# Attention heads scaled ahead of a joint output projection of 128 rows

**Profile.** The page is one execution under the profiler, slowest core; times in us unless marked ns, Lnnn a source line. Parts: engine busy times, 40 slices in busy tenths (PEclk is TensorE's granted clock), DMA queues, the critical chain, the costliest instruction groups (busy, mean ns, idle before and its releaser), DMA issues.

```text
span 657.3 us, 15042 instructions
## 1 busy us (share of the span) xinstructions
PE 624.2 (95%) x5338; PEld 510.9 (78%) x5338; DVE 476.6 (73%) x1556; ACT 414.2 (63%) x889; POOL 121.7 (19%) x237
## 2 busy tenths in 40 slices
PE   4899999999999999999999999999999899999975
PEld 2688888867888887688888858888888467999962
DVE  3788776779787766988776688877678755677734
ACT  4776665688665666876655687656566421677743
POOL 4000000002000000000000000000002576588850
PEclk9899999999999999999999999999999999999997
DMA  6559991039996000999700050000006831333324
GB/s 141 125 118 161 152 151 29 2 89 180 165 162 86 2 1 19 113 4 4 3 1 1 2 129 1 1 1 1 2 1 201 219 55 45 90 94 88 86 88 141
DMA packets 112922, 48.58 MB, mean 74 GB/s; under 512 B 53712, under 2 KB 106192, under 8 KB 112848
## 3 DMA queue, kind: packets, MB, share of 16 engines
q1 hardware_dynamic: 110288, 42.34, 45.7%
q0 software_dynamic: 2560, 5.28, 2.3%
HBM read 14.78 MB, written 24.43 MB: 60 GB/s over the span
## 4 chain that ended last, share of the span: by engine, by line
PE 66%; POOL 12%; DVE 9%; issue 7%; DMA 3%; ACT 2%; SPq 1%; POOLq 0%; ACTq 0%; DVEq 0%
PE ps_o L1232 19%; PE ps_t L1119 18%; PE ps_s L1201 13%; PE ps_s L1203 10%; POOL y_rows L578 5%; POOL x_sorted L562 5%; PE ps_o L1242 4%; DVE k_l L781 3%; DVE q_hl L781 2%; POOL row_all L569 2%; PE ps_s L1127 1%; ACT k_h L597 1%; DMA act_s<-y_rows 1%; PE ps_s L1130 1%; DMA wr_sb<-in_L_ffn_Wg 1%
## 5 line engine op out<-in xcount | busy, mean ns | idle before, releaser
L1119 PE MATMUL ps_t<-ident,probs 128*128 128x128 f32 x1104 | 173.8, 275 | 12.3 <-ACT probs L609 11.8
L1119 PEld LDWEIGHTS ps_t<-ident,probs 128*128 128x128 f32 x1104 | 135.1, 141 | 49.2 <-issue 12.0
L637 ACT ACTIVATE probs<-probs,nmax 128x128 f32<-128x128 f32 (+15 forms) x128 | 153.6, 1200 | 21.3 <-DVE nmax L926 13.1
L935 DVE COPY probsT<-ps_t 128x512 f32<-128x512 f32 (+3 forms) x160 | 91.2, 570 | 98.9 <-PE ps_t L1119 97.8
L648 ACT ACTIVATE probsT<-ps_t 128x512 f32<-128x512 f32 (+3 forms) x160 | 89.7, 561 | 98.6 <-PE ps_t L1119 97.5
L1201 PE MATMUL ps_s<-k_h,q_hl 128*128 128x512 f32 (+3 forms) x320 | 142.4, 448 | 0.5 <-DMA k_l<-k_l 0.5
L1232 PE MATMUL ps_o<-probsT,v_sb 128*64 128x128 f32 x2176 | 139.8, 277 | 0.0
L1232 PEld LDWEIGHTS ps_o<-probsT,v_sb 128*64 128x64 f32 x2176 | 116.8, 137 | 18.1 <-issue 14.5
L921 DVE TENSOR_SCALAR_CACHE_REDUCE probs<-ps_s 128x512 f32<-128x512 f32 x192 | 128.3, 686 | 1.0 <-PE ps_t L1119 0.3
L1203 PE MATMUL ps_s<-k_l,q_hl 128*128 128x512 f32 (+3 forms) x320 | 116.9, 366 | 0.0
L530 POOL TENSOR_TENSOR rden<-rsum,gate 128x2 f32<-128x2 f32 x64 | 12.6, 197 | 401.6 <-ACT probs L637 386.5
(11 more groups left out here) (166 smaller groups left out, 711.2 us busy)
## 6 DMA issues: line engine op xcount, KB each, us to landing
x_sorted<-zeros SPq DMA_DIRECT2D x68, 258.0 KB, 9.5
k_h<-k_h SPq DMA_DIRECT2D x32, 128.0 KB, 2.3
k_l<-k_l SPq DMA_DIRECT2D x32, 128.0 KB, 2.3
w_all<-in_L_ffn_W SPq DMA_DIRECT2D x2, 2048.0 KB, 11.3
xg<-x_sorted SPq DMA_DIRECT2D x48, 65.0 KB, 1.8
act_s<-y_rows SPq DMA_DIRECT2D x3, 512.0 KB, 6.2
x_acc<-in_L_attn_tokens SPq DMA_DIRECT2D x4, 256.0 KB, 3.8
y_rows<-y_sb,row_all POOLq DMA_INDIRECT x48, 2.3
```

The source lines that it names most:

```text
L637: nc.scalar.activation(probs[s % 2][h][:, 0:w], probs[s % 2][h][:, 0:w], ACT.Exp, bias=nmax[:, row], scale=-1.0, accum_out=rsum[:, row]).t ...
L935: nc.vector.tensor_copy(probsT[s % 2][h][:, c * BT:c * BT + w // P, :].rearrange("p n i -> p (n i)"), ps_t[1][:, 0:w]).then_inc(moved1, 1)
L1119: return nc.tensor.transpose(dst, src, ident[:, :])
```

**Starting point.**

| | before |
|---|---|
| time, median of 3 | 657.73 us |
| profiled execution, its own time | 659.04 us |
| its span | 657.3 us |
| TensorE (PE) busy | 624.2 us, 95% |
| VectorE (DVE) busy | 476.6 us, 73% |
| ScalarE (ACT) busy | 414.2 us, 63% |
| GpSimd (POOL) busy | 121.7 us, 19% |
| mean granted clock of TensorE | 0.988 |
| chain that ended last | PE 66%, POOL 12%, DVE 9%, issue 7% |

**Task.**

```python
t = tokens * rsqrt(mean(tokens * tokens, -1) + eps) * rms_w
gates = sigmoid(t @ w_gates)                      # one for each token and head
score = einsum('bhie,bhje->bhij', q, k) * scale   # causal
attn = softmax(score, axis=-1)
out = einsum('bhij,bhje->bhie', attn, v) * gates
pred_values = einsum('bhne,hed->bnd', out, wo)
x = layernorm(x + pred_values)
x = layernorm(x + ffn(x))
```

**Patch.** The sigmoid gate itself is now made at the start (a reciprocal of 128x128 on VectorE). For each tile GpSimd takes the row sum to the power -1, multiplies it by the gate, broadcast to 64 columns for each head, and writes a 128x128 tile, `rden_b`. TensorE transposes it into a free quarter of `ps_o` behind the product with V. ScalarE then copies the 128x128 output of both heads at once, VectorE multiplies it in place by the transposed factor (a new unit, "scale"), one matmul of 128 contraction rows gives the sum of both heads, and VectorE adds it to `x_acc` in one instruction. VectorE's reciprocal for each tile and the memsets of `outT` are gone.

```diff
--- before.py
+++ after.py
@@ -87,11 +87,11 @@
         cut = n // 2 if n > 2 else 0
         return [(a, b) for a, b in ((0, cut), (cut, n)) if b > a]
 
-    PLACE = {"scores": -0.15, "turn": 1.0, "times_v": 0.77, "times_wo": 0.6, "project": 0.0}
+    PLACE = {"scores": -0.15, "turn": 1.0, "times_v": 0.77, "times_wo": 0.6, "project": 0.0, "scale": 1.0}
     ACT_LAG = {"scores": 0.1, "turn": -0.3, "times_v": -0.15, "project": -0.3}
     DVE_LAG = {"turn": -0.2, "times_v": -0.4, "times_wo": 0.2}
 
-    def pair_units(last, lag):
+    def pair_units(last, lag, scaled=False):
 
         placed = []
         for s in range(NT + 3):
@@ -102,6 +102,8 @@
                 stages.append([("turn", s - 1, h, c, w) for h in range(2) for c, w in chunks[s - 1]])
             if 2 <= s < NT + 2:
                 stages.append([("times_v", s - 2, 0, c, w) for c, w in pv_groups(s - 2)])
+                if scaled:
+                    stages.append([("scale", s - 2, 0, 0, 0)])
             if s >= 3:
                 stages.append([("times_wo", s - 3, 0, 0, 0)])
             if not last:
@@ -139,10 +141,11 @@
                  ending(pair_units(True, ACT_LAG),
                         [wo12, pv13, t14b, t15a, wo13, pv14, t15b, wo14, pv15, wo15, unit("turn_x", c=n0),
                          unit("turn_x", c=n1)])]
-    DVE_UNITS = [pair_units(False, DVE_LAG),
-                 ending(ahead(pair_units(True, DVE_LAG), unit("times_wo", 10), unit("stats", c=n0)),
-                        [wo12, unit("stats", c=n1), unit("norm", c=n0), t14b, pv14, wo13, t15a, t15b, pv15,
-                         unit("norm", c=n1), wo14, unit("stats", c=n2), wo15, unit("stats", c=n3)])]
+    sc13, sc14, sc15 = (unit("scale", s) for s in range(NT - 3, NT))
+    DVE_UNITS = [pair_units(False, DVE_LAG, True),
+                 ending(ahead(pair_units(True, DVE_LAG, True), unit("times_wo", 10), unit("stats", c=n0)),
+                        [wo12, unit("stats", c=n1), sc13, unit("norm", c=n0), t14b, pv14, wo13, t15a, t15b, pv15, sc14,
+                         sc15, unit("norm", c=n1), wo14, unit("stats", c=n2), wo15, unit("stats", c=n3)])]
     long_rows = {x: n for n, x in enumerate((s, h) for s in range(NT) if len(chunks[s]) > 1 for h in range(2))}
     ROWS = len(long_rows)
 
@@ -214,12 +217,14 @@
         xn = probs[0][0][:, :].rearrange("p (n d) -> p n d", d=D)
         probsT = [[sb(f"probsT{b}{h}", [P, NT, P], f32, attn) for h in range(2)] for b in range(2)]
         wo_p = sb("wo_p", [P, D], f32, attn)
-        outT = [[sb(f"outT{b}{h}", [P, P], f32, attn) for h in range(2)] for b in range(2)]
+        outT = [sb(f"outT{b}", [P, P], f32, attn) for b in range(2)]
+        rden_b = [sb(f"rden_b{b}", [P, 2, DH], f32, attn) for b in range(2)]
         gate1 = sb("gate1", [P, NT, HEADS], f32, attn)
         cmin = sb("cmin", [P, 2, NC], f32, attn)
         nmax = sb("nmax", [P, 2 * NT], f32, attn)
         rsum = sb("rsum", [P, 2 * NT], f32, attn)
         rden = sb("rden", [P, 4, 2], f32, attn)
+        minus_one = sb("minus_one", [P, 2], f32, attn)
         attn.close()
 
         moe = ExitStack()
@@ -321,7 +326,8 @@
         row_max, exp_done = sem("row_max"), sem("exp_done")
         turned, moved0, moved1 = sem("turned"), sem("moved0"), sem("moved1")
         pv_done, out_ready, wo_done, acc_done = sem("pv_done"), sem("out_ready"), sem("wo_done"), sem("acc_done")
-        loop_step, gated_sum = sem("loop_step"), sem("gated_sum")
+        inverted, factor_ready, factor_turned, unloaded = (sem(n) for n in (
+            "inverted", "factor_ready", "factor_turned", "unloaded"))
         var_ready, ln_rstd, x1_ready = sem("var_ready"), sem("ln_rstd"), sem("x1_ready")
         x1T_psum, x1T_ready = sem("x1T_psum"), sem("x1T_ready")
         lg_psum, gate_diff, gate_tanh = sem("lg_psum"), sem("gate_diff"), sem("gate_tanh")
@@ -470,9 +476,6 @@
             nc.gpsimd.memset(b2_pad[:, :, :], 0.0).then_inc(b2_set, 1)
             nc.gpsimd.memset(bs2_pad[:, :, :], 0.0).then_inc(b2_set, 1)
             nc.gpsimd.memset(zeros[:, :], 0.0).then_inc(zero_set, 1)
-            for b in range(2):
-                for h in range(2):
-                    nc.gpsimd.memset(outT[b][h][:, :], 0.0).then_inc(consts, 1)
             nc.gpsimd.iota(empty_row[:, :], pattern=[[P, SORTED // P]], base=TOPK * N,
                            channel_multiplier=1).then_inc(zero_set, 1)
             pool.wait_ge(pool_step, 3)
@@ -512,6 +515,7 @@
             nc.gpsimd.memset(carry[:, :, 1:], 1.0).then_inc(route_consts, 1)
             nc.gpsimd.memset(ones_row[:, :], 1.0).then_inc(route_consts, 1)
             nc.gpsimd.memset(halves[:, :], -0.5).then_inc(halves_set, 1)
+            nc.gpsimd.memset(minus_one[:, :], -1.0).then_inc(halves_set, 1)
             pool.wait_ge(gate_ready, 1)
 
             def row_scale(i):
@@ -521,14 +525,22 @@
                 nc.gpsimd.tensor_tensor(rstd[:, 0, cols], rstd[:, 1, cols], halves[:, cols], ALU.pow).then_inc(ln_rstd, 1)
 
             def gated_sums(p):
+                if p == 0:
+                    pool.wait_ge(halves_set, 2)
                 for s in range(NT):
                     if p == PAIRS - 1 and s == NT - 1:
-                        pool.wait_ge(halves_set, 1)
                         row_scale(0)
                     pool.wait_ge(exp_done, p * (2 * NT) + (2 * s + 2))
-                    pool.wait_ge(acc_done, p * NT + (ONE + max(s - 3, 0)))
-                    nc.gpsimd.tensor_tensor(rden[:, s % 4, :], rsum[:, 2 * s:2 * s + 2],
-                                            gate1[:, ORDER[s], bass.ds(p * 2, 2)], ALU.mult).then_inc(gated_sum, 1)
+
+                    if p > 0 or s >= 2:
+                        pool.wait_ge(factor_turned, p * NT + (s - 1))
+                    nc.gpsimd.tensor_tensor(rden[:, s % 4, :], rsum[:, 2 * s:2 * s + 2], minus_one[:, :],
+                                            ALU.pow).then_inc(inverted, 1)
+                    pool.wait_ge(inverted, p * NT + (s + 1))
+                    nc.gpsimd.tensor_tensor(rden_b[s % 2][:, :, :],
+                                            gate1[:, ORDER[s], bass.ds(p * 2, 2)].unsqueeze(2).to_broadcast([P, 2, DH]),
+                                            rden[:, s % 4, :].unsqueeze(2).to_broadcast([P, 2, DH]),
+                                            ALU.mult).then_inc(factor_ready, 1)
 
             for p in range(PAIRS - 1):
 
@@ -650,12 +662,10 @@
                             ps_t[0][:, 0:w], ACT.Copy).then_inc(moved0, 1)
 
                 def unload(s):
-                    act.wait_ge(pv_done, p * NT + (ONE + s + 1))
-
+
+                    act.wait_ge(factor_turned, p * NT + (s + 1))
                     act.wait_ge(wo_done, p * NT + (ONE + max(s - 1, 0)))
-                    for h in range(2):
-                        rows = slice(h * DH, (h + 1) * DH)
-                        nc.scalar.activation(outT[s % 2][h][rows, :], ps_o[s % 2][rows, 0:P], ACT.Copy).then_inc(out_ready, 1)
+                    nc.scalar.activation(outT[s % 2][:, :], ps_o[s % 2][:, 0:P], ACT.Copy).then_inc(unloaded, 1)
 
                 for x in units:
                     stage, s, h, c, w = x
@@ -807,9 +817,9 @@
                         x = ("project", w, 0, i - 2, 0)
                         project(x, start_fill_of[x], start_high_of[x])
             dve.wait_ge(ez_ready, 1)
-            nc.vector.tensor_scalar(gate1[:, :, :], gate1[:, :, :], 1.0, None, ALU.add).then_inc(gate_ready, 1)
-            dve.wait_ge(gate_ready, 1)
-            dve.wait_ge(consts, 7)
+            link(nc.vector.tensor_scalar(gate1[:, :, :], gate1[:, :, :], 1.0, None, ALU.add))
+            nc.vector.reciprocal(gate1[:, :, :], gate1[:, :, :]).then_inc(gate_ready, 1)
+            dve.wait_ge(consts, 3)
 
             def statistics(src, tiles):
                 for t in tiles:
@@ -895,15 +905,7 @@
                 nc.vector.tensor_tensor(gated[:, 0, cols], gated[:, 0, cols], gated[:, 1, cols],
                                         ALU.add).then_inc(gated_ready, 1)
 
-            LINKS = 2 * NT
             def pair(p, units, fill_of):
-                count = [0]
-
-                def link_in(ins):
-                    count[0] += 1
-                    ins.then_inc(loop_step, 1)
-                    dve.wait_ge(loop_step, p * LINKS + count[0])
-
                 def scores(s, h, c, w, n):
                     if c == 0 and s >= 2:
 
@@ -936,25 +938,22 @@
                             probsT[s % 2][h][:, c * BT:c * BT + w // P, :].rearrange("p n i -> p (n i)"),
                             ps_t[1][:, 0:w]).then_inc(moved1, 1)
 
-                def row_factor(s):
-                    dve.wait_ge(gated_sum, p * NT + (s + 1))
-                    link_in(nc.vector.reciprocal(rden[:, s % 4, :], rden[:, s % 4, :]))
+                def scale(s):
+
+                    dve.wait_ge(unloaded, p * NT + (s + 1))
```

(29 more changed lines are left out.)

**Forecast.** The prediction took TensorE to set the pace in attention, busy 103.55 of 105 us. From 657.7 us it took 7.4 us of TensorE's work and added 0.6 us for the tail, giving 651.0 us, range 648.0 to 655.5.

**After the run.** Change in run time: +0.23%.

The changed kernel takes 661.04 us, the one before 659.18 us (medians of 34 runs each, taken over several comparisons; the ratio is 1.0023, 95% interval 1.0013 to 1.0033). So it is 0.2% slower, where 651.0 us was forecast. The profiled execution took 661.02 us, its span is 659.3 us.

What follows compares the result with a forecast made beforehand.

Steps and rivals of the forecast that it cites:

- TensorE's sum: TensorE's issued work over 64 tiles: half an output matmul pair removed, one transpose added, net 64 x 0.115 = 7.4 us less.
- Half of the projection: At the output projection, one of two output matmuls for each tile goes: 0.225 us of the pair's 0.45 us.
- The transpose: Behind the product with V, one added 128x128 transpose on TensorE for each tile, counted at 0.11 us.
- the slow place behind V's product: The first matmul behind V's product takes 0.43 us instead of 0.23; the 0.20 us was counted as moved, not added.
- GpSimd's part: For each tile GpSimd gets a product of 128x128, some 0.4 us by estimate, with nearly two tiles of time for it.
- None of this is on the chain: The changed work of ScalarE, VectorE and GpSimd for each tile was claimed to add nothing to the chain.
- TensorE has most of a tile's work in between: From V's product to the output matmul, about 1 us of transpose, copy, product and handoffs was claimed covered by TensorE's work.
- The rival named: VectorE's in-order wait for the copy delays score and transpose bank frees: 0.2 us per tile, 12.8 us, about 663; slower 0.06.
- The tail: At the last pair's short tail, the longer path to the output matmul was claimed to cost about 0.6 us.

**Why the prediction was wrong.**

The change was forecast to save 6.7 us, at 651 us, because TensorE, the busiest engine, would issue 7.4 us less. It came out 0.2% slower (ratio 1.0023, interval 1.0013 to 1.0033).

**The main cause.** The change puts a product on VectorE between ScalarE's copy and the output matmul. At the short tiles that end each pair of heads, this product stands late in VectorE's in-order list, and TensorE waits for it. With TensorE's wait for the product taken away and VectorE's load kept (the outputs then go unscaled into the projection), the kernel took 651.3 us, against 658.1 us before the change in the same comparison (ratio 0.9896, 0.9864 to 0.9929). With a product and the wait for it alone added to the kernel before, it took 673.8 us. So the wait for the product, not the added transpose or GpSimd's work, took the gain away. That the kernel came out slower and not level is less sure: the start of the profiled execution is 2.8 us longer, more than the 1.9 us of the loss, and its cause is open (below).

**What was right: TensorE's sum.** Number the 16 tiles of a pair 0 to 15 in the order in which TensorE takes them, and measure from output matmul to output matmul. From tile 0 to tile 10 the changed kernel gains 0.17 us for each tile, more than the 0.115 us forecast. Half of the projection is worth 0.22 us, as forecast. The transpose was counted at 0.11 us, and the slow place behind V's product (0.43 us for a score matmul instead of 0.23) as moved to it in full. In the trace the transpose takes 0.26 us there and the score matmul behind it 0.23 us, together 0.06 us more than before: a transpose pays 0.15 us for that place, not 0.20. GpSimd's part was told as one product of 0.4 us. It is that (0.40 us) and a power of 0.69 us, where a product of 0.20 us was before. Both are early enough: the trace has one wait for them, of 0.2 us.

**The step that failed: "None of this is on the chain", and on the longer path "TensorE has most of a tile's work in between".** The forecast read the balance of engines in one stretch of 105 us, 103.55 us for TensorE beside 82.13 for VectorE, and took it for all tiles but the last pair's tail. That is an average over long tiles and seams, a seam being the stretch from tile 10 of a pair to tile 0 of the next. Each of the three seams takes 35.1 to 35.5 us instead of 33.8 us. Without the wait it takes 32.8 to 33.0 us. So the wait costs 2.3 to 2.5 us at each, over 7 us of the gain in all. It comes from two places.

At tiles 14 and 15 VectorE itself sets the pace. The chain of the kernel before at the third seam (start, length, piece):

```profile
381.24 0.68 DVE k_l L781
381.94 0.69 DVE k_l L781
...
391.40 0.69 DVE q_hl L781
392.10 0.70 DVE q_hl L781
392.84 1.16 PE ps_s L1127 x8
```

From 381.2 to 392.8 us the chain lies on VectorE, which makes 16 subtractions of 0.7 us for the next pair's K and Q (the last ends at 394.2 us). A matmul that newly waits for VectorE waits behind those that stand ahead of its product. The chain of the changed kernel goes through the product itself:

```profile
377.90 0.21 DVE outT L944
378.15 0.49 PE ps_o L1242 x2
...
394.55 0.69 DVE q_hl L791
395.27 0.29 DVE x_acc L951
395.57 0.20 DVE outT L944
395.81 0.49 PE ps_o L1242 x2
```

The first two of these lines are of the other place, tiles 11 and 12, before those subtractions. There the kernel before has its chain on TensorE, and still more of the wait's cost arises there: of the 2.3 us at this seam, 1.35 us fall between tiles 10 and 13 and 0.9 us between tiles 13 and 15. For tile 11 ScalarE's copy was ready at 371.2 us. VectorE then stood idle until 371.9 us, held in its list by a move that needed TensorE's transposes, made this move and a piece of the next scores, and came to the product at 373.15 us.

The Trainium skill, Trainium Architecture — The Big Picture, section Inside one NeuronCore, says that each engine has its own instruction stream and that engines are synchronized only through semaphores. The trace fits this, and shows a consequence: for tile 14 the copy was ready at 387.1 us, and VectorE, idle for 31% of the span, came to its product only at 389.3 us, when its own stream had got there.

**The rival named had the right engine and the wrong direction.** The way to slower was told as VectorE held up by its wait for the copy, which would keep score and transpose banks from TensorE, at 0.2 us on every tile, or about 663 us (the forecast's own terms add up to 663.7 us). That hardly happens after the change: VectorE waits for the copy three times, 2.6 us in all, and these are in the last pair's tail. It is TensorE that waits for VectorE: its matmuls at four of a pair's 16 tiles (11, 12, 14 and 15), 8.5 us in all. Moving the products earlier at those four tiles turned one wait into the other: TensorE's waits went from 8.5 us to none on its matmuls, VectorE's grew from 2.6 to 17.7 us, and the kernel took 656.3 us. So a part of the loss was the place in the list. The rest was not recovered by this one placing; that it is the length of the path is argued, not shown.

**The tail was too small.** It was put at 0.6 us. From tile 10 of the last pair to the shared network it took 3.1 us more (21.39 against 18.31 us). VectorE's products for tiles 14 and 15 wait 1.10 and 0.56 us for their copies and hold up the normalisations behind them, which start 17.8 us behind tile 10 instead of 14.1 us. With these put ahead, beside the earlier products, the stretch took 20.1 us and the kernel 654.0 us, ratio 0.9915 (0.9895 to 0.9935), against 660.5 us for the unedited change in the same comparison. The other 1.8 us of the tail are not explained by a run. Four products of each pair, moved in the list, and one group of four instructions turn the change from no gain into 0.85%.

**What stays open.** The profiled start is 2.8 us longer, with TensorE at its lower clock level for longer (6.8 against 3.4 us). GpSimd's memsets, put back, did not change that (661.2 us against 660.5 us). It does not explain where the forecast gain went, since the kernel without the wait has 1.5 us of it and is still 1.0% faster than before. But it can decide the sign of so small a difference: the changed kernel's executions have a median granted clock of 0.989, those of the kernel before, in the last comparison, 0.991. The gate's reciprocal, 0.95 us at 31.5 us, comes after the clock had already fallen at 26.2 us.

**What to carry to other kernels.**

When a change moves work off the busiest engine by way of another one, read the chain in each stage, at seams and ends above all, and not the busy shares: a matmul that newly waits for an engine waits for all that stands ahead in that engine's list, and for whatever this waits for in turn. If the path gets one more engine, place the new instruction where its input is just ready in the short tiles too, and look for what it then holds up. Here, moving such instructions, and four normalisations, in one list left the kernel 5.2 us faster than before the change, of 6.7 us that were forecast.

**What the runs showed of the hardware.**

The first instruction of 128 columns behind V's product (matmuls of 64 columns) takes longer in the chain than the same instruction elsewhere, and those behind it do not: a float32 score matmul 0.43 us instead of 0.23 us, a float32 transpose of 128x128 0.26 us instead of 0.11 us. So a transpose put ahead of the score matmul there adds only 0.06 us. That the step from 64 to 128 columns is the reason is not shown.

GpSimd's cost follows the operation more than the size: the power of 128x2 elements takes 0.69 us, where the product of 128x2 took 0.20 us before, and the product of 128x128 takes 0.40 us.

TensorE's clock in the start is not the same in each trace. Four matmuls of 512 columns behind the third set of transposes, before the change and after it:

```profile
15.79 1.88 PE L1130 MATMUL ps_s<-tT,wkq_p 128*128 128x512 f32 x4
```

```profile
17.34 2.89 PE L1128 MATMUL ps_s<-tT,wkq_p 128*128 128x512 f32 x4
```

Such a matmul took 1.06 us up to 13.9 us before the change and up to 19.4 us after it, and 0.59 us behind that: by their lengths TensorE went from its lower level (1.2 GHz) to its upper one (2.4 GHz) there, though the profile's row shows a granted clock of 1.00 for both stretches. The row then shows 0.50 from 20.7 us for 3.4 us before the change, and from 26.2 us for 6.8 us after it. The engine had been idle for 2.0 us (18.5 to 20.5 us) in the first case and for 1.4 us (24.0 to 25.4 us) in the second before it fell. The Trainium skill, TensorE: Matmul & The Clock Gate, Part 1: The HAM clock gate, says that the number of matmuls at the low level in the start differs between runs of one kernel. The two traces of the changed kernel do not show that: in both the slow matmuls end at 19.3 to 19.4 us. In three kernels that differ from it only behind the start they end at 15.0, 15.9 and 19.3 us. The mean granted clock of the kernel before differs between its runs, from 0.986 to 0.995 in 23 of them.
